# The count of sources inside the first projection, and a rank that compares each pair of tiles once

## What was changed

The count is cut in 124 blocks: 5 before the projection's weights, 3 after each group's statistics, 2 beside each tile's transposes. Every block is still two comparisons on VectorE and 13 matmuls. In the rank, tile a is compared only with tiles a to 48; a comparison's bf16 result is kept (two buffers for each engine), its row sums go to rk, and TensorE sums its columns, tile by tile, into psR: a node of a later tile b has 128 - (column sum) smaller keys in tile a, ties included. `share_tiles` gives each tile's comparison to VectorE or ScalarE. All 49 tiles are scattered in groups of 7 in the same stage, from unrolled code. The copy of the keys that was slightly lowered, for ties, falls away.

```diff
+def share_tiles():
+    of, load = [], [0.0, 0.0]
+    for a in range(NT):
+        cost = [(NT - a) * 1.0 + 2.5, (NT - a) * 1.8 + 2.5]
+        k = min((0, 1), key=lambda q: load[q] + cost[q])
+        load[k] += cost[k]
+        load[0] += 2.5
+        of.append(k)
+    return of
+
+HIST_NORM, HIST_TILE = 3, 2
+HIST_GROUP = HIST_NORM + HIST_TILE * G
+HIST_FIRST = ET // HB - NG * HIST_GROUP + HIST_NORM
...
 # VectorE, projection stage
+                    def one_hot(b, u):
+                        dve.wait_ge(hist_done, ONE + b)
+                        dve.tensor_tensor(oh_lo[:, u, :, :], iota_t[:, :, :],
+                                          lo[:, dyn(b * HB, HB)].unsqueeze(1).to_broadcast([P, P, HB]), ALU.is_equal)
+                        dve.tensor_tensor(oh_hi[:, u, :, :], iota_t[:, 0:NT, :],
+                                          hi[:, dyn(b * HB, HB)].unsqueeze(1).to_broadcast([P, NT, HB]), ALU.is_equal
+                                          ).then_inc(oh_ready, 1)
...
+                        for k in range(HIST_NORM):
+                            one_hot(b + k, (even + k) % 2)
                         dve.wait_ge(sqrt_ready, ONE + g + 1)
...
                             dve.wait_ge(hT_done, ONE + g * G + t + 1)
                             dve.tensor_copy(hT[:, t, :, :], psT[:, t % 2, 0:2, :]).then_inc(hT_copied, 1)
+                            for k in range(HIST_TILE):
+                                one_hot(b + HIST_TILE * t + k, (even + HIST_TILE * t + k) % 2)
...
 # TensorE, projection stage
+                    def count(b, u):
+                        pe.wait_ge(oh_ready, ONE + b + 1)
+                        for t in range(HB):
+                            ins = pe.matmul(psH[:, 0:NT], oh_lo[:, u, :, t], oh_hi[:, u, :, t],
+                                            start=False, stop=False, skip_group_check=True)
+                        ins.then_inc(hist_done, 1)
...
                                 ins.then_inc(proj_done, 1)
+                                for k in range(HIST_TILE):
+                                    count(b + HIST_TILE * u + k, (even + HIST_TILE * u + k) % 2)
+                            elif ahead:
+                                for k in range(HIST_NORM):
+                                    count(b - HIST_NORM + k, (even - HIST_NORM + k) % 2)
...
 # rank, ScalarE
+                        for k, a in enumerate(tiles_of[1]):
...
+                            act.activation(sign[:, a * P:NP], keys[:, a * P:NP], ACT.Sign, bias=key[:, a:a + 1], scale=-1.0
+                                           ).then_inc(sign_ready, 1)
...
+                            reuse(act, a)
+                            act.activation(less[:, 1, k % 2, a * P:NP], sign[:, a * P:NP], ACT.Relu, accum_out=rk[:, 0, a:a + 1]
+                                           ).then_inc(compared[1], 1)
 # rank, VectorE
+                        def compare(a):
+                            reuse(dve, a)
+                            dve.tensor_scalar(less[:, 0, nth[a] % 2, a * P:NP], keys[:, a * P:NP], key[:, a:a + 1], 0.0, ALU.is_lt,
+                                              ALU.add, accum_out=rk[:, 0, a:a + 1]).then_inc(compared[0], 1)
...
+                        def ranks(g):
+                            at, last = slice(g * G, (g + 1) * G), (g + 1) * G - 1
+                            for k in range(2):
+                                dve.wait_ge(compared[k], ONE + by[:last + 1].count(k))
+                            link(dve.tensor_tensor(rk[:, 0, at], rk[:, 0, at], rk[:, 1, at], ALU.add))
+                            link(dve.scalar_tensor_tensor(rk[:, 0, at], iota[:, at], float(P), rk[:, 0, at], ALU.mult, ALU.add))
+                            dve.wait_ge(col_done, ONE + 1 + last)
+                            dve.tensor_tensor(rank[:, at], rk[:, 0, at], psR[:, at], ALU.subtract).then_inc(rank_out, 1)
+                        g = 0
+                        for a in range(NT):
+                            ties(a)
+                            if by[a] == 0:
+                                compare(a)
+                                if a >= (g + 1) * G:
+                                    ranks(g)
+                                    g += 1
 # rank, TensorE
+                        for a in range(NT):
+                            pe.wait_ge(compared[by[a]], ONE + nth[a] + 1)
+                            pe.wait_ge(rank_out, ONE + (a + 1) // G)
+                            for b in range(a + 1, NT):
+                                ins = pe.matmul(psR[:, b:b + 1], less[:, by[a], nth[a] % 2, b * P:(b + 1) * P], ones_b[:, :],
+                                                start=False, stop=False, skip_group_check=True)
+                            if a < NT - 1:
+                                ins.then_inc(col_done, 1)
```

More of the change, by code:

```diff
@@ L53 @@
 NG = NT // G
-DVE_TILES = NT - 21
-ACT_TILES = NT - DVE_TILES
 T = 448
@@ L67 @@
 HB = 13
-assert STEPS % 4 == 0 and DVE_TILES % 2 == 0 and DVE_TILES % G == 0 and NT % G == 0 and NTT * T == NP and ET % HB == 0 and N < NP
+assert STEPS % 4 == 0 and NT % G == 0 and NTT * T == NP and ET % HB == 0 and N < NP
+def share_tiles():
[10 more added lines that the diff above has]
+HIST_FIRST = ET // HB - NG * HIST_GROUP + HIST_NORM
+assert HIST_FIRST >= HIST_NORM and (2 * HIST_GROUP) % 2 == 0
 class Chain:
@@ L136, in build @@
         row0_d = dram("row0_d", (NP, ROWG))
-        key_d = dram("key_d", (2 * NP,))
+        key_d = dram("key_d", (NP,))
         hs_d = dram("hs_d", (NP, D))
@@ L191, in _ @@
                     dve.tensor_copy(iota_b[:, :], iota[:, :]).then_inc(const_ready, 1)
+        count_ctx = ctx.enter_context(ExitStack())
+        psH = ps("psH", [P, 512], F32, count_ctx)
         with ExitStack() as c:
             scope[0] = c
+            src_all = sb("src_all", [P, ET], I32, c)
+            part_all = sb("part_all", [P, ET], I32, c)
+            lo = sb("lo", [P, ET], BF16, c)
+            hi = sb("hi", [P, ET], BF16, c)
+            iota_t = sb("iota_t", [P, P, HB], BF16, c)
+            oh_lo = sb("oh_lo", [P, 2, P, HB], BF16, c)
+            oh_hi = sb("oh_hi", [P, 2, NT, HB], BF16, c)
+            zero_b = sb("zero_b", [P, NT], BF16, c)
+            src_loaded, oh_ready, hist_done, zero_ready = sem("src_loaded"), sem("oh_ready"), sem("hist_done"), sem("zero_ready")
             gatT = sb("gatT", [P, 2, D], F32, c)
@@ L223, in _ @@
                 def _(sp):
+                    sp.dma_start(src_all[:, :], io["src"].rearrange("c e -> (c e)").rearrange("(p q) -> p q", p=P)
+                                 ).then_inc(src_loaded, 16)
                     sp.dma_start(gatT[:, :, :], io["gat_wT"].rearrange("(c p) f -> p c f", p=P)).then_inc(w_loaded, 16)
@@ L260, in _ @@
                     dve.memset(ablk[:, :, :], 0.0).then_inc(ablk_zero, 1)
+                    def one_hot(b, u):
[5 more added lines that the diff above has]
+                                          ).then_inc(oh_ready, 1)
+                    dve.memset(zero_b[:, :], 0.0).then_inc(zero_ready, 1)
+                    dve.tensor_copy(iota_t[:, :, :], iota[:, :].unsqueeze(2).to_broadcast([P, P, HB]))
+                    dve.wait_ge(src_loaded, ONE + 16)
+                    link(dve.tensor_scalar(part_all[:, :], src_all[:, :], P - 1, None, ALU.bitwise_and))
+                    link(dve.tensor_copy(lo[:, :], part_all[:, :]))
+                    link(dve.tensor_scalar(part_all[:, :], src_all[:, :], 7, None, ALU.arith_shift_right))
+                    link(dve.tensor_copy(hi[:, :], part_all[:, :]))
+                    for b in range(HIST_FIRST - HIST_NORM):
+                        one_hot(b, b % 2)
                     by_head = lambda c: w0[:, c, 0:ROW].rearrange("p (h f) -> p h f", h=H)
@@ L301, in _ @@
                         for p in range(2):
-                            norm(pair * 2 + p + 1, 1 - p, pair + p)
-                            rest(pair * 2 + p, p)
+                            g = pair * 2 + p
+                            b, even = g * HIST_GROUP + HIST_FIRST, HIST_FIRST + p * HIST_GROUP
+                            norm(g + 1, 1 - p, pair + p, b, even)
+                            rest(g, p, b + HIST_NORM, even + HIST_NORM)
                     link.leave(NG // 2)
-                    rest(NG - 1, 0)
+                    rest(NG - 1, 0, HIST_FIRST + (NG - 1) * HIST_GROUP, HIST_FIRST + (NG - 1) * HIST_GROUP)
                 @block.scalar
@@ L336, in _ @@
                 def _(pe):
+                    def count(b, u):
[4 more added lines that the diff above has]
+                        ins.then_inc(hist_done, 1)
+                    pe.wait_ge(zero_ready, ONE + 1)
+                    pe.matmul(psH[:, 0:NT], ident_b[:, :], zero_b[:, :], start=True, stop=False,
+                              skip_group_check=True).then_inc(hist_done, 1)
+                    for b in range(HIST_FIRST - HIST_NORM):
+                        count(b, b % 2)
```

(169 more changed lines are left out.)

47 lines of the change are left out of this document (13 added, 34 removed).

## The computation

```python
h = maximum(layernorm(x), 0)
proj = (h @ gat_w.T).reshape(n, 4, 64)        # s_src, s_tgt follow from it
deg  = segment_sum(ones(E), src, n)           # the count of sources
perm = argsort(deg + deg_noise, stable=True)
y    = mamba(h[perm])                         # a scan over sorted nodes
```

## Baseline

| what | us |
|---|---|
| median of 3 runs | 6227.73 |
| the profiled execution, and its span | 6231.14, 6229.3 |
| normalization and projection, start to end | 18.2 to about 140 |
| tables of the edges | about 141 to 193.2 |
| count: edges' load issued to last matmul | 195.6 to 400.7 |
| keys loaded on all partitions: issued | 406.1 |
| rank: to its last sum | about 422 to 665.5 |
| scatter of the last 21 tiles, to the next stage's start | 667.3 to 705.5 |
| busy in the whole span: TensorE, VectorE, ScalarE, GpSimd | 68%, 61%, 42%, 55% |

### Its profile

One profiled execution on the slowest core, in us unless ns is written; L12 is line 12 of the kernel. 1 busy time (PEld: TensorE's weight loads), 2 busy tenths in 40 slices (PEclk: granted clock), 3 DMA queues, 4 the chain that ended last, 5 costly groups with the idle time before them and its releaser, 6 DMA issues. The chain is left out here.

```text
span 6229.3 us, 114645 instructions
## 1 busy us (share of the span) xinstructions
PE 4229.5 (68%) x20568; PEld 2679.0 (43%) x20569; DVE 3830.1 (61%) x9319; ACT 2644.3 (42%) x6554; POOL 3433.2 (55%) x3545
## 2 busy tenths in 40 slices
PE   4650375788788888888887476646776667767674
PEld 3540132454444444444544365524444444444442
DVE  4879465788888888888886477743333333333334
ACT  3029445777777777777774355510000000000000
POOL 0001102777777777777774111037777777777774
PEclk8555677999999999999998788867667776777766
DMA  4011233444444444444434211133333333333334
GB/s 129 19 51 34 77 104 127 116 110 121 121 121 120 121 120 120 121 121 121 120 108 122 86 48 44 39 91 106 107 106 106 106 106 106 106 106 106 106 106 144
DMA packets 292938, 630.67 MB, mean 101 GB/s; under 512 B 65889, under 2 KB 176750, under 8 KB 292751
## 3 DMA queue, kind: packets, MB, share of 16 engines
q0 software_dynamic: 170032, 475.60, 28.0%
q1 hardware_dynamic: 122847, 154.43, 7.6%
HBM read 552.39 MB, written 77.40 MB: 101 GB/s over the span
## 5 line engine op out<-in xcount | busy, mean ns | idle before, releaser
L1038 POOL DMA_INDIRECT ring<-row_d,idx_stage x1812 | 1760.8, 972 | 896.6 <-issue 495.7
L2018 POOL DMA_INDIRECT ring<-row_d,idx_stage x1612 | 1528.7, 948 | 651.5 <-issue 490.1
L2103 PE MATMUL psAcc<-ring,sel 128*128 x3424 | 1417.0, 560 | 637.9 <-SPq L2049 515.5
L2103 PEld LDWEIGHTS psAcc<-ring,sel 128*128 128x128 f32 x3424 | 839.7, 269 | 1214.9 <-issue 1086.8
L2083 DVE TENSOR_TENSOR acc<-acc,psAcc 128x260 f32 x856 | 364.2, 426 | 1288.5 <-PE psAcc L2103 1262.2
L1148 PE MATMUL psAcc<-wrow,sel 128*128 128x260 f32 x3616 | 1006.8, 401 | 0.5 <-DVE wrow L1135 0.5
L2030 ACT COPY idx_stage<-src_tbl 128x2 uint32 (+1 forms) x806 | 154.2, 192 | 1882.3 <-SPq L2054 1851.4
L1148 PEld LDWEIGHTS psAcc<-wrow,sel 128*128 128x128 f32 x3616 | 631.9, 192 | 235.9 <-DVE wrow L1135 144.6
L1135 DVE TENSOR_TENSOR wrow<-ring,psW 128x780 f32<-128x780 f32 (+2 forms) x900 | 622.6, 692 | 1.0 <-ACT psW L1128 1.0
L1356 PE MATMUL psY<-hc,ident 128*128 128x448 f32 x896 | 463.1, 599 | 224.0 <-DVE hc L1301 223.5
L1048 ACT ACTIVATE square<-iota_b,dst_tbl 128x128 bf16<-128x128 bf16 x1820 | 580.9, 392 | 0.0
(11 more groups left out here) (333 smaller groups left out, 5945.0 us busy)
## 6 DMA issues: line engine op xcount, KB each, us to landing
ring<-row_d,idx_stage POOLq DMA_INDIRECT x3424
xg<-in_x SPq DMA_DIRECT2D x14, 896.0 KB, 7.4
row_d<-rg SPq DMA_DIRECT2D x7, 924.0 KB, 5.0
row_d<-acc SPq DMA_DIRECT2D x7, 910.0 KB
h_d<-hg SPq DMA_DIRECT2D x7, 896.0 KB, 8.9
keys<-key_d SPq DMA_DIRECT2D x1, 6272.0 KB, 18.3
xs<-hs_d SPq DMA_DIRECT2D x14, 448.0 KB, 5.1
sz_d<-sz SPq DMA_DIRECT2D x14, 448.0 KB
```

Source lines behind the costliest of these rows:

```text
L1038: pool.indirect_dma_start(ring[:, u, t, :], None, row0_d, bass.IndirectOffsetOnAxis(idx_stage[:, u, t:t + 1], 0)).then_inc(gathered[u], 16)
L2018: pool.indirect_dma_start(ring1[:, u, t, :], None, row1_d, bass.IndirectOffsetOnAxis(idx1[:, u, t:t + 1], 0)).then_inc(gathered1[u], 16)
L2103: ins = pe.matmul(psAcc[:, p, 0:ROW], sel1[:, p, t, :], ring1[:, dyn(chunk % SLOTS1, 1), t, :].rearrange("p a r -> p (a r)"), start=(t == ...
```

## Measured

Change in run time: -3.2%.

The changed kernel takes 6026.06 us (median of 4 runs, 6020.2 to 6030.95) against 6226.87 us (4 runs): ratio 0.9675, 95% interval 0.9659 to 0.9692, 201 us less. Its profiled span is 6029.2 us.

| stage, us | before | after | count moved alone | rank changed alone |
|---|---|---|---|---|
| projection | 125.9 | 271.0 | 270.8 | 125.0 |
| tables of the edges | 51.5 | 51.8 | 51.5 | 51.8 |
| count (before) and keys | 210.5 | 6.2 | 7.3 | 209.0 |
| keys loaded, rank, scatter | 299.5 | 160.9 | 300.0 | 161.0 |
| all that follows | 5523.8 | 5520.8 | 5518.3 | 5518.1 |

A forecast was written before the change was run, and what follows sets the result against it. The prediction took the count as bound by VectorE and the old rank by VectorE beside ScalarE. Its terms, -201 - 8 + 150 - 108 = -167, gave 6060 us, range 6015 to 6115.

The forecast's parts named there:

- The count's stage falls away, -201: Early stages: without the count's own stage the keys can be loaded near 205 us instead of 406, -201 us.
- the keys' load shrinks, -8: Before the rank: the keys shrink by half, about -8 of the 16 us before the rank starts.
- The projection becomes VectorE's and grows by 150: Projection: VectorE binds with 204 + 45 us and some waits for two buffers, about 272 us instead of 122, +150.
- The other case of the forecast: Projection: if the clock falls to 0.50, TensorE's 124 x 1.4 us of counting plus some 140 of projection bind, +195.
- Rank and scatter, -108: Rank and scatter: 283 us before; rank 150 and about 25 for the last scatters give 175, so -108.
- the old rank bound by VectorE: Old rank: VectorE binds with 28 tiles of 6746 ns, beside ScalarE's 21 tiles of 5522 + 5430 ns.
- VectorE's ties and sums: New rank: 101 us of VectorE comparisons become about 135 us with ties and sums.
- The waits: New rank: waits of VectorE, ScalarE and TensorE on each other bring the rank to 150 us.
- TensorE's price: New rank: 1176 matmuls at about 100 ns each at clock 0.50, some 120 us of TensorE.
- The tail after the last rank: End of the rank stage: about 25 us for the last scatters.
- The way to slower: Projection at 0.50, engines in turns (+230), rank 365 us by 276 ns one-column matmuls (+82): +103, 6331 us; slower 0.03.

## Review

### Why the prediction was right, and where its steps failed

The time was forecast as 6060 us, in a range of 6015 to 6115; it is 6026. The main cause of the 201 us is that the rank compares each pair of tiles once: with the rank changed alone the kernel took 6084.5 us (-145), and with all pairs compared again in the changed kernel 6132.5 us (+106, one run). The count in the projection adds the rest: moved alone it gave 6162.3 us (-68 by the medians, -58 by the lengths of the stages it touches).

*The count's stage falls away, -201, and the keys' load shrinks, -8.* Measured: -204.3 and -7.6 us. Right, though the load took 18.7 us before and not the 16 of the forecast.

*The projection becomes VectorE's and grows by 150.* The forecast added 204 us of comparisons to VectorE's own 45 us, which leaves 23 us for waits in its 272 us. The stage takes 271.0 us, 145.1 more, but this step failed in its mechanism, and two errors made up for each other. VectorE's added work was taken as 124 x 1.60 us plus 5 by adding the lengths of two instructions; they overlap, a block comes every 1.44 us, and VectorE's busy time from 15 us to the stage's end rose from 47.2 to 229.9 us, by 183. Its waits for TensorE were about as forecast, 22.6 us. The 19 us of work too many were made up by another 19 us in which VectorE is idle, which the forecast had nowhere: 6.9 us at the stage's end before the next one starts, 3.4 us for the load of the sources, and smaller ones. The engine was wrong too: in the stretches beside the tiles TensorE is the one that is never idle (20.00 of 20 us). That it binds there, two more kernels show: with the high one-hot arrays made for the first two blocks only, VectorE was 47 us less busy and the stage 6.9 us shorter; with six of each thirteen counting matmuls left out the stage was 28.1 us shorter. At 3.56 us of TensorE against 3.28 of VectorE per tile it is nearly a tie, which is why a sum over VectorE came out right. The other case of the forecast, TensorE at a granted clock of 0.50 (+195, where its own terms give 192), did not come: the granted clock over the projection was 0.89, before and after.

*Rank and scatter, -108.* They fell by 131.0 us: the term that was mis-sized, and most of the 34 us between forecast and time. The forecast called the old rank bound by VectorE. ScalarE bound it, as the kernel before shows in the rank's window (busy us of TensorE, its weight loads, VectorE, ScalarE and GpSimd behind the length) and in VectorE's wait before the last sum:

```profile
424.80:665.50 240.70, 0.00 (x0) 0.00 (x0) 208.98 (x183) 231.90 (x63) 26.89 (x28) 0.50 0.09 29
```
```profile
DVE rank L670 <- ACT below L683: 13.6, 1, 13.6
```

The sum doesn't use that reading. For the new rank the forecast put VectorE, ScalarE and TensorE at about 135, 120 and 120 us, added waits of each on the others, and got 150; the rank takes 126.7, with VectorE busy for 122.8 and ScalarE for 116.1. Two terms make up the 23 us. VectorE's ties and sums were put at 34 us beyond its comparisons and took 18 (122.8 with 104.5 of comparisons). The waits were put at 15 us, and VectorE is idle for 3.9: they stood for three engines that are nearly equally busy, and TensorE's price was wrong: 1176 column sums at 100 ns, by doubling the 54 ns of a row with other operands at the higher clock. They took 35.5 us, 30 ns each, at a granted clock of 0.50, so TensorE was never near the others and held VectorE up for 1.6 us in all. The tail after the last rank was put at 25 us and took 23.

*The way to slower, one-column matmuls at 276 ns each.* That is the length of one counting matmul in its row, and they overlap, so it is not their pitch; 26 of them in a row took 2.61 us.

### What to carry to other kernels

Work that is hidden in a stage is priced on both engines that it uses, per repeat of the loop (here 3.56 against 3.28 us a tile): the one with less slack sets the stage, and relieving the other gave nearly nothing here (6.9 us for 47 of busy time). A stream of small matmuls is priced by its pitch in a row with the same layout of weights, not by the mean length of one, and not by scaling with the clock. Halving a quadratic comparison pays by the engine that bound it (ScalarE, from 231.9 to 116.1 us busy, in a rank that fell from 240.7 to 126.7), and its transposed half was almost free here, because TensorE was idle in that stage.

### What the runs showed of the hardware

Where the weights lie decides what a one-column matmul costs. In a kernel that repeats the rank's column sums with the 128 bf16 weight columns taken apart, one more took 27 ns with the columns side by side, 37 ns at 8 B apart, 69 at 16 B, and no more beyond (62 at 26 B, 65 at 36 B, 64 at 98 B), all at a granted clock of 0.50. The Trainium skill, page "SBUF — State Buffer", in the section "Door 1: The DMA port swizzle", says that SBUF is read in lines of 16 bytes and that each access to a new line pays a penalty; the trace agrees in that the cost stops growing at 16 B (69, then 62 to 65 ns). It differs in where the cost begins: the page counts a stride of 8 bf16 as free, while here 8 bf16 (16 B) cost the full 69 ns and 4 (8 B) already 37, and the measurement decides. That the lines are the cause is not shown.

The sums' 27 ns were measured at the lower clock. The Trainium skill, page "TensorE: Matmul & The Clock Gate", in the section "Wait — 56ns, not 53.3ns?", puts the smallest distance between two matmuls at about 25 ns however few columns they have; the trace agrees, with 27.

The counting matmuls hardly follow TensorE's clock: 26 of them took 2.88 us in the kernel before at a granted clock of 0.50 (first row), and 2.61 us in the changed kernel from 68 to 74 us, at 1.00. Nor do they follow the matmuls beside them (second and third row, from the timeline of the changed kernel): four projection matmuls of a tile took 1.97 us at 56.1 us and 1.05 us at 68.8 us, the 26 counting matmuls behind them 2.65 and 2.61 us.

```profile
303.52 2.88 PE L599 MATMUL psH<-oh_hi,oh_lo 128*128 128x49 bf16 x26 [0.28 <-DVE oh_hi L573]
```
```profile
56.13 1.97 PE L434 MATMUL psR<-w,hT 128*128 128x264 f32 x4
57.89 2.65 PE L394 MATMUL psH<-oh_hi,oh_lo 128*128 128x49 bf16 x26
```

So TensorE's pace is not what sets them in the main; with weights 26 B apart, the reading of them is the likely part, which the one-column matmuls with weights 26 B apart (62 ns against 27) support and don't prove for 49 columns.
